# The block loads of a triangular inverse: issued earlier, in four parts, with one copy moved to VectorE and one root moved to the end

## The chip, the cores and the metric

The kernel runs on one core of a Trainium2 chip. The metric is the device time of one execution in microseconds (us). Lower is better. Engines are named as in the profile: PE (TensorE, with PEld for its weight loads), DVE (VectorE), ACT (ScalarE), POOL (GpSimd), SP (SyncE, which here issues DMAs; SPq is its queue).

## The reference

The reference is a network of four layers, each with an attention-like part and a feed-forward part. The change touches only the attention part of the last layer, a chunked gated delta rule with 32 value heads (two to each of 16 key heads) over 512 tokens:

```python
L = -jnp.matmul(kbc, jnp.swapaxes(kc, -1, -2), precision=prec) * decay
L = jnp.where(tri_incl, 0.0, L)
attn = solve_triangular(eye - L, jnp.broadcast_to(eye, L.shape), lower=True)
v_intra = jnp.matmul(attn, vbc, precision=prec)
k_cumdecay = jnp.matmul(attn, kbc * jnp.exp(g_cum)[..., None], precision=prec)
# then over the chunks of a head, in order:
a_i = jnp.matmul(q_i, jnp.swapaxes(k_i, -1, -2), precision=prec) * dm_i
v_new = v_i - jnp.matmul(kcd_i, state, precision=prec)
out_i = jnp.matmul(q_i * jnp.exp(g_i)[..., None], state) + jnp.matmul(a_i, v_new)
new_state = state * jnp.exp(g_last)[..., None, None] + jnp.matmul(k_scaled_T, v_new)
# and on the output:
xf = core * silu(z)
var = jnp.mean(xf * xf, axis=-1, keepdims=True)
out = (xf * jax.lax.rsqrt(var + EPS) * norm_weight) @ W_out
```

What matters here is the inverse of a unit triangular matrix for each chunk and head, and the normalisation (the root of a mean square) of each chunk's output.

## The kernel before

The last layer's attention is the function `delta_and_looked_up`, with one program for each engine, and semaphores between them. The kernel uses chunks of 128 tokens. Its main loop has 64 iterations w: 16 key heads times 4 chunks. An iteration works on four problems at once (`PR` = 4: two batches times two value heads). w % 4 is the chunk in the head.

The work is staged over several iterations. In iteration w the engines do, for different w: the scores and the triangular matrix v0 of w+2, the inverse of w (its joins of 32-wide and 64-wide blocks), the state's step of w-1, and the normalisation and output projection of w-2.

The inverse starts from 16x16 blocks on the diagonal, eight in each of the four problems, which are inverted by forward substitution on POOL (`substitute`, 14 steps of a multiplication and an addition on 32 partitions). The blocks lie across the partitions of v0, so they go through DRAM: `store_v0` (L1978) writes all of v0 (256 KB) to `v_dram`, `load_blocks` (L1988) reads the diagonal blocks twice into POOL's layout, as z16 (which the substitution turns into the result) and l16. `store_t` (L1983) and `load_t` (L1997) take the result back through `t_dram` into `t_narrow`, which DVE widens (`widen`, `turn_wide`, L2762, L2769) for PE's `join_a`. `load_off` (L2005) copies off-diagonal blocks from v0.

All of these DMAs are issued by SP, in the order in which its program is written, each behind its waits. In SP's iteration w it is: weights of a later head, `load_gates(w+4)`, `store_v0(w+2)`, `store_t(w+1)`, `load_blocks(w+2)`, `load_t(w+1)`, `load_off(w+2)`. The waits that matter: `store_v0` waits for DVE's v0, `store_t` for the end of a substitution, `load_blocks` for the store of v0 to land, `load_t` for the store of the result.

POOL also computes the inverse root for the normalisation (`root`: an addition and a power on 128x4 elements). `root(w-3)` stands inside `substitute(w)`, ahead of its step 12 of 14. It waits for ACT's squares (`square`, L2507). Behind it come ACT's `normed` (L2515; in every fourth iteration DVE's, L2805) and PE's transposes `turn_out` (L2251), in which the normalised rows are turned for the projection.

PE's iteration w starts with `join_a(w)` (L2128, matmuls of L2136), then `close_b(w-1)`, `make_scores(w+2)` (which DVE's `make_v0(w+2)`, L2740, waits for), a part of the projections of a later head, `close_a(w)`, `join_c(w-1)`, a second part, `turn_out(w-2)`, `join_b(w)`, and the state's matmuls. The inverse grows in the PSUM bank BZ. Its lower right halves are copied out by ACT in `copy_half` (L2476), behind `close_b`. DVE's iteration starts with `close_wa(w)`, then `make_v0(w+2)`, `make_far`, `make_at` and `make_qg`.

## Time and profile before

| | us |
|---|---|
| median of 3 runs | 2035.2 (2030.88 to 2038.93) |
| the profiled execution, its own time | 2038.93 |
| its span, first to last instruction | 2037.1 |
| PE busy | 1814.5 (89%) |
| DVE busy | 1318.8 (65%) |
| ACT busy | 1110.4 (55%) |
| POOL busy | 853.1 (42%) |

Busy times are shares of the whole span. The loop that the change touches is the last part of it. The stretch from 945.5 to 1907.6 us is used below as its steady state: it is from PE's start of iteration 2 to its start of iteration 58. An engine's idle time says little by itself. What counts is which wait ends last.

### The profile page before, as it was taken

The numbers are of one execution on the slowest core, as the hardware profiler recorded it, in microseconds if no ns is written. First come the engines' busy times: TensorE is split into PE (matmuls) and PEld (weight loads), VectorE is DVE, ScalarE is ACT, GpSimd is POOL, SyncE is SP. The second block draws the span as 40 slices with busy tenths as digits, with TensorE's granted clock in tenths as the row PEclk, the third lists the DMA queues.
The fourth block names the chain that finished last, engine by engine and source line by source line (L and its number), as shares of the span: only waits on it lengthen the run. The fifth ranks groups of instructions, "written<-read, shape, count | busy, mean of one in ns | idle before, by whom it ended". The sixth has DMA issues, their size and how long they took to land.

```text
span 2037.1 us, 46106 instructions
## 1 busy us (share of the span) xinstructions
PE 1814.5 (89%) x16855; PEld 1192.1 (59%) x16855; DVE 1318.8 (65%) x2778; ACT 1110.4 (55%) x3015; POOL 853.1 (42%) x2131
## 2 busy tenths in 40 slices
PE   7799997877899896898999999998999999999876
PEld 5422565432243574346777777766777777776765
DVE  2544564695578433627787778777787887777642
ACT  2366232215321452526776777776777777767743
POOL 0521222223100330115655565666666666565550
PEclk7899999998999797998999999999999999999987
DMA  5035433110010632203222223222222232222210
GB/s 135 22 108 163 106 48 52 51 62 1 1 44 14 172 115 85 48 11 60 54 63 47 59 50 66 53 57 52 52 65 59 52 65 54 59 51 50 47 26 21
DMA packets 246494, 122.30 MB, mean 60 GB/s; under 512 B 138272, under 2 KB 234016, under 8 KB 246016
## 3 DMA queue, kind: packets, MB, share of 16 engines
q1 hardware_dynamic: 240320, 109.06, 22.3%
q0 software_dynamic: 5952, 10.29, 2.3%
q8 instruction: 137, 2.24, 0.5%
q14 instruction: 85, 0.70, 0.1%
HBM read 87.90 MB, written 37.65 MB: 62 GB/s over the span
## 4 chain that ended last, share of the span: by engine, by line
PE 22%; POOL 17%; ACT 9%; issue 5%; DMA 4%; DVE 2%; SPq 1%; POOLq 0%; ACTq 0%; DVEq 0%
POOL a_z L2669 7%; POOL a_term L2665 6%; DMA a_l<-a_v_dram 4%; PE ps L2062 3%; PE ps L2268 3%; PE ps L2072 3%; POOL a_rstd L2652 2%; PE ps L2299 2%; ACT a_sq L2512 2%; PE ps L2220 2%; PE ps L2208 1%; PE ps L2258 1%; ACT a_v_new L2504 1%; ACT L2443 1%; PE ps L2238 1%
## 5 line engine op out<-in xcount | busy, mean ns | idle before, releaser
L2669 POOL TENSOR_TENSOR a_z<-a_z,a_term 32x14 f32<-32x14 f32 (+6 forms) x896 | 298.9, 334 | 70.2
L2665 POOL TENSOR_TENSOR a_term<-a_z,a_l 32x14 f32<-32x14 f32 (+6 forms) x896 | 278.7, 311 | 65.5
L2062 PE MATMUL ps<-all_xn,a_w_qkv 128*128 128x512 f32 x512 | 247.7, 610 | 0.0
L2693 DVE SCALAR_TENSOR_TENSOR a_qkv<-a_raw,a_taps,a_qkv 128x512 f32<-128x512 f32 x300 | 207.6, 741 | 0.0
L2659 POOL MEMSET a_z<- 32x16 f32 x64 | 7.7, 120 | 334.8 <-DMA a_l<-a_v_dram 334.8
L2072 PE MATMUL ps<-a_w_z,all_xn 128*128 128x256 f32 x512 | 135.3, 412 | 0.3
L2062 PEld LDWEIGHTS ps<-all_xn,a_w_qkv 128*128 128x128 f32 x512 | 93.0, 193 | 72.8 <-issue 67.5
L2268 PE MATMUL ps<-a_out_t,a_w_out 128*128 128x256 f32 x512 | 130.8, 401 | 0.8 <-ACT a_out_t L2529 0.8
L2268 PEld LDWEIGHTS ps<-a_out_t,a_w_out 128*128 128x128 f32 x512 | 106.1, 208 | 18.6 <-ACT a_out_t L2529 1.2
L390 POOL DMA_INDIRECT f_rows<-a_row,a_slots x32 | 35.3, 1104 | 184.6 <-DVE a_of_tile L380 139.1
L2072 PEld LDWEIGHTS ps<-a_w_z,all_xn 128*128 128x128 f32 x512 | 100.8, 204 | 17.7 <-ACT a_out_t L2529 2.0
L2258 PE MATMUL ps<-a_ident,a_xnorm 128*128 128x128 f32 x256 | 43.0, 294 | 73.8 <-ACT a_xnorm L2522 44.5
L2744 DVE SCALAR_TENSOR_TENSOR a_v<-ps,a_gates,a_decay 128x128 f32<-128x128 f32 x256 | 72.0, 344 | 54.9 <-PE ps L2108 54.9
L2504 ACT ACTIVATE a_v_new<-ps,a_gates 128x128 f32<-128x128 f32 x256 | 73.0, 368 | 53.5 <-PE ps L2220 51.7
L2417 ACT ACTIVATE a_raw<-ps 128x512 f32<-128x512 f32 x128 | 75.5, 592 | 45.9 <-PE ps L2062 42.1
L2791 DVE SCALAR_TENSOR_TENSOR a_rest<-ps,a_gates,a_v_row 128x128 f32<-128x128 f32 x192 | 54.1, 344 | 69.6 <-PE ps L2208 69.6
L2258 PEld LDWEIGHTS ps<-a_ident,a_xnorm 128*128 128x128 f32 x256 | 29.8, 148 | 110.0 <-issue 109.8
L850 POOL DMA_INDIRECT f_sums<-a_y,a_xs x23 | 36.1, 1569 | 136.4 <-ACT a_y L799 133.4
L2529 ACT ACTIVATE a_out_t<-ps,a_nw 128x512 f32<-128x512 f32 x64 | 44.0, 687 | 83.4 <-PE ps L2258 83.4
L630 PE MATMUL ps<-a_w,a_xt 128*128 x184 | 86.6, 593 | 0.6 <-ACT a_xt L779 0.6
L2839 DVE TENSOR_TENSOR all_x<-all_x,ps 128x512 f32<-128x512 f32 x64 | 44.0, 687 | 60.0 <-PE ps L2268 60.0
L2458 ACT ACTIVATE a_v_row<-ps 128x512 f32<-128x512 f32 x64 | 38.1, 596 | 81.2 <-PE ps L2119 81.2
(344 smaller groups left out, 4615.0 us busy)
## 6 DMA issues: line engine op xcount, KB each, us to landing
a_gc_rows<-a_g_dram SPq DMA_DIRECT2D x64, 256.0 KB, 4.8
a_v_dram<-a_v SPq DMA_DIRECT2D x64, 256.0 KB, 2.4
a_w<-in_f_w SPq DMA_DIRECT2D x24, 512.0 KB, 4.6
a_w_qkv<-in_a_w SPq DMA_DIRECT2D x16, 512.0 KB, 4.0
a_w_z<-in_a_w SPq DMA_DIRECT2D x16, 256.0 KB, 2.9
a_w_out<-in_a_wo SPq DMA_DIRECT2D x16, 256.0 KB, 3.2
a_v_off<-a_v SPq DMA_DIRECT2D x256, 4.0 KB, 1.8
a_xs<-f_rows SPq DMA_DIRECT2D x25, 130.0 KB, 2.0
```

The costliest lines, as they stand in the source:

```text
L630: mm = pe.matmul(ps[:, bank + i % 2, :], xt[:, i % 2, k, :], w[:, bass.ds(e, 1), first + k * FF:first + (k + 1) * FF], start=k == 0, stop= ...
L2062: mm = pe.matmul(ps[:, to, :], w_qkv[:, k, mt * P:(mt + 1) * P], xn[:, k, b * T:(b + 1) * T], start=k == 0, stop=k == KC - 1)
L2072: mm = pe.matmul(ps[:, to, i * 256:(i + 1) * 256], xn[:, k, tt * P:(tt + 1) * P], w_z[:, k, :], start=k == 0, stop=k == KC - 1)
L2258: mm = pe.transpose(bank(BR)[:, r, :], xnorm[:, r, :], ident[:, :])
L2268: mm = pe.matmul(bank(BO)[:, B * m:B * (m + 1), :], w_out[:, v, m * P:(m + 1) * P], out_t[:, v::VPK, :], start=v == 0, stop=v == VPK - 1)
L2417: act.activation(raw[:, mt, b, TAPS - 1:], ps[:, of, :], ACT.Copy).then_inc(raw_ready, 1)
L2504: act.activation(v_new[:, r, :], bank(BR)[:, r, :], ACT.Copy, scale=gate(K_BETA, w, r)).then_inc(vnew_ready, 1)
L2665: pool.tensor_tensor(term[:, 0:j, j + 1:], z[:, 0:j, j:j + 1].broadcast_to([HP, j, n]), rows[:, j:j + 1, j + 1:].broadcast_to([HP, j, n]), ...
L2669: pool.tensor_tensor(z[:, 0:j, j + 1:], z[:, 0:j, j + 1:], term[:, 0:j, j + 1:], ALU.add).then_inc(sub_step, 1)
L2693: step = dve.scalar_tensor_tensor(to, rows, tap, to, ALU.mult, ALU.add)
L2744: dve.scalar_tensor_tensor(v0[:, w % 4, r, :], bank(BK)[:, 2 * (r // VPK) + 1, :], gate(K_NBETA, w, r), decay[:, r, :], ALU.mult, ALU.mult ...
L2791: dve.scalar_tensor_tensor(rest[:, r, :], bank(BR)[:, r, :], gate(K_NEG, w, r), v_row[:, w % 4, r, :], ALU.mult, ALU.add).then_inc(rest_re ...
```

## The change

1. `v_dram` is laid out with the four problems' rows side by side, so that `store_v0` writes 2 KB in a row for each partition. Before, it wrote four rows of 512 B.
2. `load_blocks` therefore needs one DMA for each problem and each target: eight DMAs on 8 partitions each, in place of two on 32.
3. On SP, `load_blocks(w+2)` goes ahead of `store_t(w+1)`, and `load_off(w+2)` ahead of `load_t(w+1)`.
4. On POOL, `root` leaves the substitution and stands behind it.
5. Of ACT's copy of the lower right halves, the two problems of the first batch go to DVE (`copy_z_half`), behind `close_wa` and ahead of `make_v0`. It waits for both of ACT's copies. PE's `close_a` of the next iteration, `close_c` and `solve` wait for it.

```diff
-    PITCH = SB * P + SB
-    v_dram = nc.dram_tensor("a3_v_dram", (2, PR * NB * PITCH), F32).ap()
+    PITCH = SB * PR * P + SB
+    v_dram = nc.dram_tensor("a3_v_dram", (2, NB * PITCH), F32).ap()
...
                 def store_v0(w):
                     sp.wait_ge(v0_ready, PR * (w + 1))
-                    rows = v_dram[w % 2, :].rearrange("(r x) -> r x", r=PR)[:, 0:P * P]
-                    sp.dma_start(rows.rearrange("r (p c) -> p r c", p=P), v0[:, w % 4, :, :]).then_inc(v0_stored, 16)
+                    sp.dma_start(v_dram[w % 2, 0:P * PR * P].rearrange("(p r c) -> p r c", p=P, r=PR),
+                                 v0[:, w % 4, :, :]).then_inc(v0_stored, 16)
...
                 def load_blocks(w):
                     sp.wait_ge(v0_stored, 16 * (w + 1))
                     if w >= 1:
-                        sp.wait_ge(l_loaded, 32 * w)
-                    blocks = v_dram[w % 2, :].rearrange("(p x) -> p x", x=PITCH)[:, 0:SB * P].rearrange(
-                        "p (j c) -> p j c", j=SB)[:, :, 0:SB]
-                    for to in (z16, l16):
-                        sp.dma_start(to[:, w % 2, :].rearrange("p (j c) -> p j c", j=SB), blocks).then_inc(l_loaded, 16)
+                        sp.wait_ge(l_loaded, 128 * w)
+                    blocks = v_dram[w % 2, :].rearrange("(b x) -> b x", b=NB)[:, 0:SB * PR * P].rearrange(
+                        "b (j r c) -> b j r c", j=SB, r=PR)
+                    for r in range(PR):
+                        for to in (z16, l16):
+                            sp.dma_start(to[r * NB:(r + 1) * NB, w % 2, :].rearrange("b (j c) -> b j c", j=SB),
+                                         blocks[:, :, r, 0:SB]).then_inc(l_loaded, 16)
...
                     if made(w + 2):
                         store_v0(w + 2)
+                    if made(w + 2):
+                        load_blocks(w + 2)
                     if made(w + 1):
                         store_t(w + 1)
                     if made(w + 2):
-                        load_blocks(w + 2)
+                        load_off(w + 2)
                     if made(w + 1):
                         load_t(w + 1)
-                    if made(w + 2):
-                        load_off(w + 2)
...
                     pe.wait_ge(wa_ready, w + 1)
                     if w >= 1:
+                        pe.wait_ge(zh_ready, w)
                         pe.wait_ge(t_far_ready, FAR * w)
...
                 def close_c(w):
 
                     pe.wait_ge(wc_ready, w + 1)
+                    pe.wait_ge(zh_ready, w + 1)
...
                         pe.wait_ge(rest_ready, PR * grown_before(w))
+                    pe.wait_ge(zh_ready, w + 1)
                     pe.wait_ge(inv_ready, w + 1)
...
-                    act.activation(inv[SECOND, w % 2, :, SECOND], bank(BZ)[SECOND, :, SECOND],
+                    act.activation(inv[SECOND, w % 2, NEAR:, SECOND], bank(BZ)[SECOND, NEAR:, SECOND],
                                    ACT.Copy).then_inc(th_ready, 1)
...
                 def substitute(w):
 
-                    LATE = SB - 4
-                    pool.wait_ge(l_loaded, 32 * (w + 1))
+                    pool.wait_ge(l_loaded, 128 * (w + 1))
...
-                        if j == LATE and made(w - 3):
-                            root(w - 3)
...
                     if made(w + 2):
                         substitute(w + 2)
-                    elif made(w - 1):
+                    if made(w - 1):
                         root(w - 1)
...
+                def copy_z_half(w):
+                    dve.wait_ge(th_ready, 2 * (w + 1))
+                    dve.tensor_copy(inv[SECOND, w % 2, 0:NEAR, SECOND],
+                                    bank(BZ)[SECOND, 0:NEAR, SECOND]).then_inc(zh_ready, 1)
...
                     if made(w):
                         close_wa(w)
+                    if made(w - 1):
+                        copy_z_half(w - 1)
                     if made(w + 2):
                         make_v0(w + 2)
```

SP's DMAs in one iteration before, from the load of the gates' rows (gc_rows) on. v_dram is the store of v0, z and l are the blocks' loads, t_dram and t_narrow the result's store and load, v_off the off-diagonal blocks:

```order
L1975 DMA a_gc_rows<-a_g_dram 128x2x256
L1981 DMA a_v_dram<-a_v 128x4x128
L1985 DMA a_t_dram<-a_z 32x256
L1995 DMA a_z<-a_v_dram 32x16x16
L1995 DMA a_l<-a_v_dram 32x16x16
L2001 DMA a_t_narrow<-a_t_dram 128x4x16
L2010 DMA a_v_off<-a_v 16x4x16 x4
```

The same iteration of SP with the change:

```order
L1980 DMA a_v_dram<-a_v 128x512
L1996 DMA a_z<-a_v_dram 8x16x16
L1996 DMA a_l<-a_v_dram 8x16x16
L1996 DMA a_z<-a_v_dram 8x16x16
L1996 DMA a_l<-a_v_dram 8x16x16
L1996 DMA a_z<-a_v_dram 8x16x16
L1996 DMA a_l<-a_v_dram 8x16x16
L1996 DMA a_z<-a_v_dram 8x16x16
L1996 DMA a_l<-a_v_dram 8x16x16
L1985 DMA a_t_dram<-a_z 32x256
L2012 DMA a_v_off<-a_v 16x4x16 x4
L2003 DMA a_t_narrow<-a_t_dram 128x4x16
```

The loads of the blocks stand between the store of v0 and that of the result, and the load of the result is the last of the row, behind the four of v_off.

POOL before, the end of a substitution with the root (a_var and a_rstd) in it, and the start of the next one (the memset):

```order
L2669 TENSOR_TENSOR a_z<-a_z,a_term 32x11x4
L2650 ISA
L2650 TENSOR_SCALAR a_var<-a_sums 128x4
L2652 TENSOR_TENSOR a_rstd<-a_var,a_half 128x4
L2665 TENSOR_TENSOR a_term<-a_z,a_l 32x12x3
L2669 TENSOR_TENSOR a_z<-a_z,a_term 32x12x3
L2665 TENSOR_TENSOR a_term<-a_z,a_l 32x13x2
L2669 TENSOR_TENSOR a_z<-a_z,a_term 32x13x2
L2665 TENSOR_TENSOR a_term<-a_z,a_l 32x14
L2669 TENSOR_TENSOR a_z<-a_z,a_term 32x14
L2659 MEMSET a_z 32x16
```

And with the change:

```order
L2671 TENSOR_TENSOR a_z<-a_z,a_term 32x11x4
L2667 TENSOR_TENSOR a_term<-a_z,a_l 32x12x3
L2671 TENSOR_TENSOR a_z<-a_z,a_term 32x12x3
L2667 TENSOR_TENSOR a_term<-a_z,a_l 32x13x2
L2671 TENSOR_TENSOR a_z<-a_z,a_term 32x13x2
L2667 TENSOR_TENSOR a_term<-a_z,a_l 32x14
L2671 TENSOR_TENSOR a_z<-a_z,a_term 32x14
L2655 ISA
L2655 TENSOR_SCALAR a_var<-a_sums 128x4
L2657 TENSOR_TENSOR a_rstd<-a_var,a_half 128x4
L2663 MEMSET a_z 32x16
```

The root stands between two substitutions, with all of the steps ahead of it.

## Rows read from the trace of the kernel before

**Rows 1.** The page, part 4: the chain that ended last, by engine and by line.

```profile
PE 22%; POOL 17%; ACT 9%; issue 5%; DMA 4%; DVE 2%; SPq 1%; POOLq 0%; ACTq 0%; DVEq 0%
```

**Rows 2.** Busy time by engine in one stretch (window, length, busy us, PEclk, DMA share, GB/s).

```profile
945.50:1907.60 962.10, 908.87 (x11933) 697.40 (x11931) 748.05 (x1779) 699.77 (x2157) 590.64 (x1742) 0.98 0.26 56
```

**Rows 3.** Waits, 945.5 to 1907.6 us: engine, line, releaser, total us, times, longest.

```profile
POOL a_z L2659 <- DMA a_l<-a_v_dram: 214.6, 56, 4.9
...
PE ps L2258 <- ACT a_xnorm L2522: 26.1, 29, 2.1
...
PE ps L2258 <- DVE a_xnorm L2811: 22.3, 14, 2.7
```

**Rows 4.** Timeline of POOL, one substitution: start, us, line, operation, [idle before <- releaser].

```profile
1407.32 0.11 POOL L2659 MEMSET a_z<- 32x16 f32 x1 [4.18 <-DMA a_l<-a_v_dram]
...
1417.30 1.02 POOL L2652 TENSOR_TENSOR a_rstd<-a_var,a_half 128x4 f32<-128x4 f32 x1
...
1420.72 0.61 POOL L2669 TENSOR_TENSOR a_z<-a_z,a_term 32x14 f32<-32x14 f32 x1
```

**Rows 5.** Timeline of PE, iterations 28 to 33: first instructions of join_a (L2136), turn_out (L2258).

```profile
1393.63 0.42 PE L2136 MATMUL ps<-a_t_wide,a_v_off 32*32 32x32 f32 x28
...
1402.31 0.63 PE L2258 MATMUL ps<-a_ident,a_xnorm 128*128 128x128 f32 x4 [2.01 <-ACT a_xnorm L2522]
...
1409.88 0.42 PE L2136 MATMUL ps<-a_t_wide,a_v_off 32*32 32x32 f32 x28
...
1419.26 0.63 PE L2258 MATMUL ps<-a_ident,a_xnorm 128*128 128x128 f32 x4 [2.68 <-DVE a_xnorm L2811]
...
1429.15 0.23 PE L2136 MATMUL ps<-a_t_wide,a_v_off 32*32 32x32 f32 x4
...
1454.01 0.30 PE L2258 MATMUL ps<-a_ident,a_xnorm 128*128 128x128 f32 x1 [0.57 <-ACT a_xnorm L2522]
...
1463.93 0.26 PE L2136 MATMUL ps<-a_t_wide,a_v_off 32*32 32x32 f32 x7
...
1478.45 0.34 PE L2136 MATMUL ps<-a_t_wide,a_v_off 32*32 32x32 f32 x17
```

**Rows 6.** Timeline of SP's DMA issues, iterations 28 and 30: start, us, line, transfer.

```profile
1396.61 0.36 SPq L1981 DMA_DIRECT2D a_v_dram<-a_v  x1
1403.17 0.33 SPq L1985 DMA_DIRECT2D a_t_dram<-a_z  x1
1403.60 0.37 SPq L1995 DMA_DIRECT2D a_z<-a_v_dram  x1
1404.01 0.49 SPq L1995 DMA_DIRECT2D a_l<-a_v_dram  x1
...
1405.08 2.51 SPq L2010 DMA_DIRECT2D a_v_off<-a_v  x4
...
1431.02 0.37 SPq L1975 DMA_DIRECT2D a_gc_rows<-a_g_dram  x1
```

**Rows 7.** Timeline of DVE: v0 in c0, widen in c0, v0 in c2.

```profile
1395.45 1.13 DVE L2744 SCALAR_TENSOR_TENSOR a_v<-ps,a_gates,a_decay 128x128 f32<-128x128 f32 x4 [1.00 <-PE ps L2108]
...
1407.53 0.34 DVE L2764 TENSOR_TENSOR a_t_wide<-a_t_narrow,a_side 128x128 f32<-128x128 f32 x1 [0.24 <-DMA a_t_narrow<-a_t_dram]
...
1430.98 1.13 DVE L2744 SCALAR_TENSOR_TENSOR a_v<-ps,a_gates,a_decay 128x128 f32<-128x128 f32 x4 [1.00 <-PE ps L2108]
```

**Rows 8.** Timeline of ACT: the halves' copy in c0 and c2, and normed in c0.

```profile
1394.69 0.38 ACT L2480 ACTIVATE a_inv<-ps 64x256 f32<-64x256 f32 x1
...
1400.89 1.28 ACT L2522 ACTIVATE a_xnorm<-a_xf,a_rstd 128x128 f32<-128x128 f32 x4 [2.18 <-POOL a_rstd L2652]
...
1431.61 0.38 ACT L2480 ACTIVATE a_inv<-ps 64x256 f32<-64x256 f32 x1
```

**Rows 9.** The line of the store of v0 (L1981), 945 to 1908 us, 56 DMAs.

```profile
DMA to landing us min/median/max: 2.3/2.4/4.7
```

**Rows 10.** The line of the blocks' loads (L1995), 945 to 1908 us, 112 DMAs.

```profile
DMA to landing us min/median/max: 1.8/2.4/3.9
```

More of the change, by code:

```diff
@@ L1890, in delta_and_looked_up @@
             "wa_psum", "wa_ready", "a_psum", "za_ready", "tb_ready", "wb_psum", "wb_ready", "b_psum")
-        (th_ready, wc_psum, wc_ready, c_psum, inv_ready) = sems(
-            "th_ready", "wc_psum", "wc_ready", "c_psum", "inv_ready")
+        (zh_ready, th_ready, wc_psum, wc_ready, c_psum, inv_ready) = sems(
+            "zh_ready", "th_ready", "wc_psum", "wc_ready", "c_psum", "inv_ready")
         (ks_psum, rest_ready, x_psum, vnew_ready, o_psum, ds_psum, state_ready) = sems(
```

## The prediction

> **What bounds the kernel now.** I read the page first, then the delta stage in its steady stretch. The page's chain spends 17% of the span on POOL (GpSimd) and 4% on one DMA, `a_l<-a_v_dram` [rows 1]. The stage runs 64 iterations w of 17.2 us, four to a head, here called c0 to c3 by w % 4. From the start of iteration 2 to that of iteration 58 it takes 962.1 us, 14 heads, so 68.7 us a head, with PE busy for 94% of it at a granted clock of 0.98 [rows 2]. So two things share the bound. PE has little idle time, and nearly all of it stands in one place: before `turn_out` (L2258), 26.1 + 22.3 = 48.4 us, because the normalised rows are late, copied by ACT or, in c1, by DVE [rows 3]. Without that wait a head would take 68.7 - 48.4/14 = 65.2 us. And POOL waits 214.6 us, 3.8 us an iteration, for the blocks of the next substitution [rows 3].
>
> Why the rows are late is seen in one iteration. POOL's memset opens a substitution at 1407.32, the power of `root` (L2652) starts at 1417.30, and the last addition ends at 1421.33: 14.0 us of POOL work, with root inside it [rows 4]. DVE then normalises and PE turns at 1419.26, 0.94 us after the power's end at 1418.32 [rows 4, 5]. The substitution could not begin sooner, since SP issues the loads of the blocks only after the store of the last result: 1403.17, 1403.60 and 1404.01, and POOL restarts at 1407.32 [rows 4, 6]. End to end that is 4.2 + 14.0 = 18.2 us where POOL is the bound, and less where it waits for PE's side.
>
> **The change, part by part.** *The loads go ahead of the store.* What POOL waited for (3.8 us an iteration) no longer starts from its own end but from v0. What is late next is a longer chain. v0(w+2) is finished by DVE 2.95 us after PE starts iteration w: PE starts at 1393.63, the four v0 operations end at 1395.45 + 1.13 = 1396.58, and SP stores at once, at 1396.61 [rows 5 to 7]. From there it runs: store, loads, the whole substitution of w+2, `root(w-1)`, the normalised rows, and PE's `turn_out(w-1)` in iteration w+1. From that turn PE needs 9.9 us to the start of the next iteration where it turns in c1 (1419.26 to 1429.15) or in c3 (1454.01 to 1463.93) [rows 5], and then 2.95 us to the next v0. So this chain closes over two iterations: their sum cannot be less than chain + 9.9 + 2.95.
>
> *One load becomes four (eight DMAs for two).* The new DMAs have 8 partitions; no row shows that shape. An issue takes 0.37 or 0.49 us for today's loads, and four `v_off` DMAs take 2.51 us, 0.63 each [rows 6]. I take 0.49 + 0.04 of gap, the second of two loads behind each other, as six or seven of the eight will be; bounds 0.41 and 0.67 with the gap. Seven issues stand ahead of the last: 3.7 us (2.9 to 4.7). Below nothing is excluded, since the eight issue in sequence on SP. A load of today lands in 1.8/2.4/3.9 us, minimum, median and maximum [rows 10]; I take the median 2.4, since each DMA has a quarter of the pieces but the last follows seven others.
>
> *The store is in 2 KB rows instead of 512 B.* Today it lands in 2.3/2.4/4.7 us [rows 9]. I take 2.4 in c0. The lower bound is 1.8, the smallest landing of the much smaller load [rows 10]. In c2 the `gc_rows` load goes out at 1431.02, right ahead of the store [rows 6]; there I take 2.9, a fifth of the way to the slowest.
>
> The Trainium skill, page "DMA: Bandwidth & Descriptors", section "Anatomy of one DMA — SWDGE (gpsimd) path", gives a DMA some 2.0 us fixed plus its bytes at 436 GB/s, an estimate of 2.6 us for the store and 2.0 us for a load. The trace's 2.4 and 2.4 bear the fixed part out; by the page's figures a chain would be 0.2 us shorter and the result 6 us lower.
>
> *root leaves the substitution and follows it.* POOL's work stays 14.0 us in all, but the power ended 1418.32 - 1407.32 = 11.0 us after the memset and now ends after all 14.0: +3.0 us on the chain to `turn_out` [rows 4]. For the substitution itself this is a gain of the wait for the squares, but its result is not urgent.
>
> *DVE takes half of a copy from ACT.* ACT's copy (L2480) gets shorter by about a tenth of a us, and DVE gets one of about 0.3 us that waits for ACT's two copies. Behind it on DVE queue v0, and with it PE's part 1, and the store. In c0 ACT's copy starts at 1394.69 and would be through at about 1395.0; DVE then ends its copy at 1395.3, ahead of the v0 start at 1395.45, hidden by the wait for PE's scores [rows 7, 8]. In c2 ACT is late: its copy starts at 1431.61 and ends near 1431.9, so v0 starts near 1432.2 and not at 1430.98 [rows 7, 8]: +1.2 us on the chain that begins in c2. If ACT's copy were early there too, this term is nothing.
>
> *load_off goes ahead of load_t, and both behind the eight loads.* Worked out as a rival below, since here the chain is longer.
>
> **Sum.** Chain from v0 of c0 to the turn in c1: store 2.4 + issue 3.7 + landing 2.4 + handovers 0.2 + POOL 14.0 + rows to PE 0.94 = 23.65 us. With 9.9 + 2.95 this makes c0 + c1 = 36.5 us. From v0 of c2 to the turn in c3 the rows go through ACT's four operations, from 1400.89 to the turn at 1402.31, so 1.45 us with the handover instead of 0.94 [rows 5, 8]. That makes 24.15, + 0.5 for the store, + 1.2 for the late v0, + 12.85 = 38.7 us. A head is 75.2 us, against 68.7: +6.5. It does not matter in which of the two iterations of a pair PE stalls. Besides the 14 heads of the stretch there are two iterations before it, without a turn, and six behind it and the tail, which I count as one head more: 15 heads, +97 us. The sum stands on an execution of 2038.9 us (span 2037.1); the median of the runs is 3.7 us lower and I add to that: 2035.2 + 97 = 2133 us.
>
> With all the cheap bounds (store 1.8 in both pairs, issue 2.9, landing 1.8) c0 + c1 is 34.5 us and c2 + c3 is 36.2: 70.7 us a head, +30 us, 2065. On the dear side 1.0 more for each store, 1.0 for issue and 0.6 for landing make +2.6 a chain: +78 us, 2211.
>
> **The rivals.**
> (A) *Faster.* POOL's 214.6 us of waits go and PE's 48.4 us at `turn_out` with them: 65.2 us a head, -3.5, 15 times -52: 1983 us. For it speaks that POOL is on the chain that ends last and that the loads can go out at 3 us into the iteration where they now go out at 10. Place and price: it needs a pair of iterations in 32.6 us, so a chain of at most 32.6 - 12.85 = 19.8 us. Against it: POOL's 14.0 us are in it, and the DMA part would have to be 4.7 us, where I count 8.5 and the cheap ends make 6.5.
> (B) *No change; the SP queue binds instead.* Should the chain be short after all, `t_narrow` comes late. In c0: v0 at 2.95, store 2.4, eight issues 4.3, result stored by 10.1, four `v_off` issues 2.5, landing 2.4, so `widen` at 15.1 us, and the next iteration starts 2.3 us later as it does from 1407.53 to 1409.88 [rows 5, 7]: 17.4 us for an iteration that takes 14.5 where nothing is late (1463.93 to 1478.45) [rows 5]. 65.2 + 2.9 + part of the late v0 = 68.7 or a little more: 2035 to 2045 us. In my forecast c0 may be this long, and c1 is shorter for it.
> (C) *Slower by more, through the clock.* The granted clock is 0.98 in the stretch [rows 2], so about 19 us of its 962 are lost to the 1.2 GHz level. PE's wait at the turn grows from 3.5 us a head to about 10, in gaps of some 3 to 5 us. If the loss grows with it, it is 54 us, +35: 2168. By the Trainium skill, page "TensorE: Matmul & The Clock Gate", section "HAM oscillation — how this bites in real kernels", waits for data that leave PE idle bring it back at the low clock; the 0.98 agrees that this is already so now and then.
>
> **Chances.** Forecast 0.66, C 0.20, B 0.05, A 0.09. The range reaches from the cheap bounds, 2065, to 2200, beyond C and nearly to the dear side. It leaves out A and B (0.14) and the last few per cent above. A measurement of this kernel tells about 0.5%, 10 us, from no change: faster 0.09 (A), same 0.05 (B), slower 0.86 (forecast and C).
>
> **What would show it.** The waits before POOL's memset (L2659) should not go away but shrink only where they were longest, and be released by the last of eight loads, which is issued 8.5 to 10 us into the iteration. The wait of PE at `turn_out` should grow from 48 to about 140 us in the stretch, in c1 and c3, and hardly in c0 and c2. The power of `root` should start right behind the last addition, some 7 us into c1 and c3. v0 in c2 should start 1.2 us later than in the other three. The loads' issue time says which end of the bounds holds. I am wrong if the eight loads are through by 8 us into an iteration, if the 14.0 us of POOL shrink without root in them, or if the turn comes on time while iterations of c0 are the ones that have grown.

## The result, and the profile after

The changed kernel takes 2094.9 us (median of 4 runs, 2085.1 to 2096.2), and the kernel before 2033.6 us beside it. The ratio is 1.0287, 95% interval 1.0249 to 1.0326, so the change costs 2.9%, some 58 us. The profiled execution took 2078.7 us, 39.7 us more than the profiled one of before. It is the fastest execution of the changed kernel, and the one of before is the slowest of that kernel's four here. So the traces show 39.7 us of the price. The other 19 us or so are in runs that left no trace, and for them there are only the ratios. The forecast was 2133 us, range 2065 to 2200. Direction and range held. The size was too large, and PE's new idle time does not stand where the forecast had it.

The page of the changed kernel, part 4, the chain that ended last, by engine and by line (of before: [rows 1]):

```profile
PE 20%; POOL 12%; DMA 8%; ACT 6%; SPq 6%; issue 5%; DVE 5%; POOLq 0%; DVEq 0%; ACTq 0%
POOL a_z L2671 5%; POOL a_term L2667 5%; DMA a_v_dram<-a_v 5%; SPq L1996 4%; PE ps L2273 3%; PE ps L2064 2%; PE ps L2074 2%; DMA a_l<-a_v_dram 2%; DVE a_v L2746 2%; SPq L2012 2%; PE ps L2304 2%; PE ps L2225 1%; PE ps L2212 1%; DMA a_t_narrow<-a_t_dram 1%; PE ps L2263 1%
```

POOL's share fell from 17% to 12%. In its place stands the way from v0 to POOL: the store of v0 (5%), SP's issue of the eight loads (L1996, 4%), then the issues of `v_off` (L2012) and the landing of `t_narrow`. SP's queue had 1% of the chain, and now has 6%.

Busy time by engine from PE's start of iteration 2 to that of iteration 58 (columns as in [rows 2]):

```profile
946.00:1945.30 999.30, 915.04 (x11931) 699.99 (x11930) 759.62 (x1835) 692.98 (x2153) 581.47 (x1738) 0.98 0.24 54
```

The 14 heads grew from 962.1 to 999.3 us, so 37.2 of the 39.7 us are here. PE is busy 6.2 us longer for the same matmuls, at a granted clock that reads 0.98 in both, and stands idle 31 us more (84.3 against 53.2 us).

The waits in that stretch (columns as in [rows 3]):

```profile
POOL a_z L2663 <- DMA a_l<-a_v_dram: 247.0, 56, 6.8
...
DVE a_t_wide L2766 <- DMA a_t_narrow<-a_t_dram: 89.8, 45, 4.6
...
PE ps L2138 <- DVE a_t_wide L2773: 27.3, 20, 2.5
...
PE ps L2263 <- ACT a_xnorm L2527: 26.2, 28, 2.2
...
PE ps L2263 <- DVE a_xnorm L2818: 17.0, 14, 2.1
...
PE ps L2064 <- DVE a_at L2737: 11.7, 19, 1.0
```

POOL's wait for its blocks, which the early loads were to shorten, grew from 214.6 to 247.0 us. POOL is busy a little less (581.5 us for 590.6) and the iterations are longer. PE's wait at `turn_out` fell a little in sum, 43.2 us against 48.4, but it moved: in c3 it is 19.7 us and was 3.7, in c1 17.0 for 22.3, and in c0 and c2 together 6.5 for 22.4. Two waits of PE are new. At `join_a` (L2138) it waits 27.3 us, 23.0 of them at the start of c1: DVE widens `t_narrow` too late, since it waited 89.8 us for that load to land. And at the projections of a later head (L2064) it waits 11.7 us, mostly in c2, for DVE's `make_at`, which stands behind `copy_z_half` and v0 in DVE's program. The two come to 39.0 us, and the 5.2 that the turn lost leave 33.8: a little more than the new idle time of 31.

In the table each row is the mean of 14 iterations of a kind, counted from PE's first matmul of `join_a`; P is the time to that of the next one. Each cell is after / before.

| | P | v0 ends | POOL's memset | `load_t` issued | widen starts | turn starts | turn to the end |
|---|---|---|---|---|---|---|---|
| c0 | 15.97 / 15.09 | 3.21 / 2.95 | 10.02 / 11.42 | 11.90 / 9.61 | 13.96 / 12.56 | 6.72 / 7.30 | 9.26 / 7.79 |
| c1 | 18.75 / 19.26 | 3.64 / 2.96 | 10.43 / 14.40 | 12.25 / 12.06 | 15.15 / 15.33 | 8.28 / 8.45 | 10.46 / 10.81 |
| c2 | 17.97 / 17.61 | 4.13 / 2.96 | 11.97 / 12.31 | 14.09 / 10.38 | 16.18 / 13.37 | 7.75 / 7.70 | 10.22 / 9.92 |
| c3 | 18.69 / 16.76 | 3.49 / 2.95 | 10.22 / 11.24 | 11.99 / 9.28 | 14.57 / 12.11 | 8.29 / 6.86 | 10.40 / 9.90 |
| sum | 71.38 / 68.72 | | | | | | |

The early loads do bring POOL forward, by 0.3 us in c2 and by 1.0 to 4.0 in the others. What stands behind them on SP's queue comes later: `load_t` goes out 2.3 to 3.7 us later in c0, c2 and c3, and with it DVE widens 1.4 to 2.8 us later. One iteration in detail, c0, which starts at 1345.12: SP's issues (start, duration, line, transfer), then POOL, DVE and PE.

```profile
1348.10 0.34 SPq L1980 DMA_DIRECT2D a_v_dram<-a_v  x1
1350.24 0.29 SPq L1996 DMA_DIRECT2D a_z<-a_v_dram  x1
1350.57 0.32 SPq L1996 DMA_DIRECT2D a_l<-a_v_dram  x1
...
1352.77 0.32 SPq L1996 DMA_DIRECT2D a_l<-a_v_dram  x1
1353.14 0.32 SPq L1985 DMA_DIRECT2D a_t_dram<-a_z  x1
1353.50 2.51 SPq L2012 DMA_DIRECT2D a_v_off<-a_v  x4
1356.11 0.54 SPq L2003 DMA_DIRECT2D a_t_narrow<-a_t_dram  x1
...
1354.38 0.12 POOL L2663 MEMSET a_z<- 32x16 f32 x1 [4.53 <-DMA a_l<-a_v_dram]
...
1366.47 1.03 POOL L2657 TENSOR_TENSOR a_rstd<-a_var,a_half 128x4 f32<-128x4 f32 x1
...
1358.10 0.29 DVE L2766 TENSOR_TENSOR a_t_wide<-a_t_narrow,a_side 128x128 f32<-128x128 f32 x1 [1.52 <-DMA a_t_narrow<-a_t_dram]
...
1360.08 0.45 PE L2138 MATMUL ps<-a_t_wide,a_v_off 32*32 32x32 f32 x32 [0.85 <-DVE a_t_wide L2773]
...
1368.42 0.63 PE L2263 MATMUL ps<-a_ident,a_xnorm 128*128 128x128 f32 x4 [1.62 <-DVE a_xnorm L2818]
```

The eight issues begin when the store has landed and take 2.9 us. The result of the last substitution was ready before them: POOL had idled 4.53 us at 1354.38, so it had ended substitution and root by about 1349.9, and the result's store was issued at 1353.14, straight behind the eight. Then come the four of `v_off`, and `t_narrow` only 3.0 us later. PE pays twice in the next iteration: 0.85 us at its start, for `t_wide`, and 1.62 us at the turn, for the rows.

### The profile page after: what moved, and what is told of

Read it like the earlier page. It is cut to its first block, busy times and chain, and to the rows that moved or that the text cites. A ratio compares the mean times of both kernels' runs of the same rounds, so it can differ in the third digit from the quotient of the medians.

```text
span 2076.8 us, 46618 instructions
## 1 busy us (share of the span) xinstructions
PE 1819.2 (88%) x16855; PEld 1193.7 (57%) x16855; DVE 1332.9 (64%) x2842; ACT 1104.7 (53%) x3015; POOL 843.5 (41%) x2131
## 4 chain that ended last, share of the span: by engine, by line
PE 20%; POOL 12%; DMA 8%; ACT 6%; SPq 6%; issue 5%; DVE 5%; POOLq 0%; DVEq 0%; ACTq 0%
POOL a_z L2671 5%; POOL a_term L2667 5%; DMA a_v_dram<-a_v 5%; SPq L1996 4%; PE ps L2273 3%; PE ps L2064 2%; PE ps L2074 2%; DMA a_l<-a_v_dram 2%; DVE a_v L2746 2%; SPq L2012 2%; PE ps L2304 2%; PE ps L2225 1%; PE ps L2212 1%; DMA a_t_narrow<-a_t_dram 1%; PE ps L2263 1%
## 5 line engine op out<-in xcount | busy, mean ns | idle before, releaser
L2667 POOL TENSOR_TENSOR a_term<-a_z,a_l 32x14 f32<-32x14 f32 (+6 forms) x896 | 284.4, 317 | 70.3
L2671 POOL TENSOR_TENSOR a_z<-a_z,a_term 32x14 f32<-32x14 f32 (+6 forms) x896 | 280.6, 313 | 70.2
L2064 PE MATMUL ps<-all_xn,a_w_qkv 128*128 128x512 f32 x512 | 248.6, 612 | 11.7 <-DVE a_at L2737 11.7
L2064 PEld LDWEIGHTS ps<-all_xn,a_w_qkv 128*128 128x128 f32 x512 | 93.2, 194 | 86.2 <-issue 82.2
L2273 PEld LDWEIGHTS ps<-a_out_t,a_w_out 128*128 128x128 f32 x512 | 106.8, 209 | 18.9 <-ACT a_out_t L2534 1.2
L2263 PE MATMUL ps<-a_ident,a_xnorm 128*128 128x128 f32 x256 | 43.2, 295 | 69.4 <-ACT a_xnorm L2527 44.4
L2798 DVE SCALAR_TENSOR_TENSOR a_rest<-ps,a_gates,a_v_row 128x128 f32<-128x128 f32 x192 | 54.1, 344 | 70.4 <-PE ps L2212 70.0
L2766 DVE TENSOR_TENSOR a_t_wide<-a_t_narrow,a_side 128x128 f32<-128x128 f32 x64 | 20.3, 318 | 101.3 <-DMA a_t_narrow<-a_t_dram 101.3
L2527 ACT ACTIVATE a_xnorm<-a_xf,a_rstd 128x128 f32<-128x128 f32 x192 | 61.1, 390 | 44.6 <-POOL a_rstd L2657 44.6
```

Of the source, the lines that this page charges most:

```text
L2064: mm = pe.matmul(ps[:, to, :], w_qkv[:, k, mt * P:(mt + 1) * P], xn[:, k, b * T:(b + 1) * T], start=k == 0, stop=k == KC - 1)
L2263: mm = pe.transpose(bank(BR)[:, r, :], xnorm[:, r, :], ident[:, :])
L2273: mm = pe.matmul(bank(BO)[:, B * m:B * (m + 1), :], w_out[:, v, m * P:(m + 1) * P], out_t[:, v::VPK, :], start=v == 0, stop=v == VPK - 1)
L2527: act.activation(xnorm[:, r, :], xfs[:, w % 2, r, :], ACT.Copy, scale=rstd[:, r:r + 1]).then_inc(xnorm_ready, 1)
L2667: pool.tensor_tensor(term[:, 0:j, j + 1:], z[:, 0:j, j:j + 1].broadcast_to([HP, j, n]), rows[:, j:j + 1, j + 1:].broadcast_to([HP, j, n]), ...
L2671: pool.tensor_tensor(z[:, 0:j, j + 1:], z[:, 0:j, j + 1:], term[:, 0:j, j + 1:], ALU.add).then_inc(sub_step, 1)
```

## The experiments

The letters in the expectations are theories: where the price lies (Q SP's queue, R the root, V the v0 that DVE's copy makes late), that a part is hidden (H) or costs nothing (N), and whether prices of single edits add up (S) or two limits lie side by side (T). In the early loads alone C stands for a collision of transfers. Ratios are to the kernel before; 1% is 20.3 us. "Head" is the sum of the four mean P, from one profiled execution. The lists of waits in this section are of 946 to 1880 us. In the changed kernel PE waits 39.7 us at the turn, 25.8 at `join_a` and 11.7 at L2064 in that stretch, and in the kernel before 45.7 us at the turn.

### From the changed kernel, one part undone

**The old layout and the two loads again** (the store writes its old rows too), with everything else as changed:

```diff
-    PITCH = SB * PR * P + SB
+    PITCH = SB * P + SB
...
-                    for r in range(PR):
-                        for to in (z16, l16):
-                            sp.dma_start(to[r * NB:(r + 1) * NB, w % 2, :].rearrange("b (j c) -> b j c", j=SB),
-                                         blocks[:, :, r, 0:SB]).then_inc(l_loaded, 16)
+                    for to in (z16, l16):
+                        sp.dma_start(to[:, w % 2, :].rearrange("p (j c) -> p j c", j=SB), blocks).then_inc(l_loaded, 16)
```

> The changed kernel with parts 1 and 2 undone: v_dram in its old layout, two loads on 32 partitions in place of eight on 8. All else stays. Theory Q (the SP queue): eight issues of about 0.36 us become two of about 0.43, so the last load goes out 2.0 us sooner and the load of t_narrow too, from 12.0 to about 10 us into an iteration. DVE's wait for t_narrow (89.8 us in the stretch) goes nearly away, the turn in c1 and c3 comes about 1.5 us sooner, and the kernel gains 35 to 55 us on the changed one (2040 to 2060). Theory V (the late v0 through the DVE copy is what costs): gain at most 15 us. Theory R (root behind the substitution costs): the turn still comes late, gain about 15 to 25 us.

Measured: 1.0017 (0.9987 to 1.0046), 2034.9 us. The head is 68.4 us. That one part is worth 2.7%, nearly the whole price of the change. The waits:

```profile
POOL a_z L2661 <- DMA a_l<-a_v_dram: 166.0, 55, 5.3
...
DVE a_t_wide L2764 <- DMA a_t_narrow<-a_t_dram: 26.2, 31, 2.7
```

Both fall together, POOL's from 230.1 and DVE's from 84.3 us in the same stretch: the six issues that are gone stood ahead of both loads. PE's wait at `join_a` falls from 25.8 to 0.6 us, and that at the turn only from 39.7 to 35.0.

**No copy on DVE**: ACT copies all of the halves, and `zh_ready` is gone.

```diff
-                    act.activation(inv[SECOND, w % 2, NEAR:, SECOND], bank(BZ)[SECOND, NEAR:, SECOND],
+                    act.activation(inv[SECOND, w % 2, :, SECOND], bank(BZ)[SECOND, :, SECOND],
...
-                    if made(w - 1):
-                        copy_z_half(w - 1)
```

> The changed kernel with part 5 undone: ACT copies all four halves again, DVE none. Theory V: v0 in c2 is finished 2.99 us into the iteration instead of 4.1, and in c3 at 3.0 instead of 3.5; both chains that begin at v0 get 1.1 and 0.5 us shorter, so 1.6 to 2.6 us a head, 25 to 40 us gained (2055 to 2070). Theory Q: the queue is what costs, v0 only shifts it; gain 10 to 20 us. If DVE's copy helped ACT: a loss.

Measured: 1.0215 (1.0167 to 1.0263), 2076.4 us. By the ratios the copy costs 0.7% here, some 15 us, but the intervals overlap, and the two profiled executions show no gain (14 heads in 998.6 us and in 999.3). v0 in c2 ends at 2.96 us again and not at 4.13, and in c3 at 3.03 and not 3.49.

**The root inside the substitution again**:

```diff
+                    LATE = SB - 4
...
+                        if j == LATE and made(w - 3):
+                            root(w - 3)
...
-                    if made(w - 1):
+                    elif made(w - 1):
                         root(w - 1)
```

> The changed kernel with part 4 undone: root stands again ahead of step 12 of 14 in the substitution. Theory R: the power ends some 2 us sooner after the memset where the turn waits for it (c3: root at 5.24, c1: at 5.49), PE's wait at turn_out falls from 43 to about 20 us, gain 20 to 35 us (2060 to 2075). Theory Q: c0 and c2 are held by t_narrow and c3 and c1 follow from the late v0, so that a sooner turn only makes the wait for t_narrow longer; gain under 12 us.

Measured: 1.0159 (1.0110 to 1.0208), 2065.9 us. The root behind costs 1.3%, 26 us. The waits say what took its place:

```profile
DVE a_t_wide L2769 <- DMA a_t_narrow<-a_t_dram: 126.5, 51, 5.3
...
PE ps L2138 <- DVE a_t_wide L2776: 38.6, 22, 4.7
...
PE ps L2263 <- DVE a_xnorm L2821: 6.6, 13, 1.1
PE ps L2263 <- ACT a_xnorm L2527: 5.4, 14, 0.4
```

At the turn PE waits 12.0 us in place of 39.7, so the chain through the root no longer decides there. But at `join_a` it waits 38.6 us in place of 25.8, and at L2064 17.8 in place of 11.7: with the root's chain shorter, the late `t_narrow` is the next limit.

**`load_t` ahead of `load_off` again**:

```diff
+                    if made(w + 1):
+                        load_t(w + 1)
                     if made(w + 2):
                         load_off(w + 2)
-                    if made(w + 1):
-                        load_t(w + 1)
```

> The changed kernel with one half of part 3 undone: load_t(w+1) ahead of load_off(w+2) again; the loads of the blocks stay ahead of store_t. Theory Q: load_t goes out at about 10.1 us (it now waits for the store of the result to land, 1.5 us after 8.6) instead of 12.0; widen comes up to 1.8 us sooner, the wait for t_narrow falls from 89.8 to under 25 us, gain 20 to 35 us (2060 to 2075). Theory R or V: nothing but 0 to 8 us.

Measured: 1.0380 (1.0329 to 1.0430), 2107.3 us, 0.9% slower still. Every theory missed this. The window of the 14 heads and PE's waits in it:

```profile
946.00:1969.00 1023.00, 936.42 (x11928) 717.92 (x11927) 760.62 (x1835) 696.27 (x2157) 589.69 (x1751) 0.95 0.23 53
```

```profile
PE ps L2263 <- ACT a_xnorm L2527: 36.4, 26, 2.9
PE ps L2263 <- DVE a_xnorm L2818: 28.8, 12, 2.9
PE ps L2064 <- DVE a_at L2737: 8.6, 14, 0.6
PE ps L2138 <- DVE a_t_wide L2773: 1.9, 3, 0.8
```

The wait at `join_a` is gone, as meant, and c0 is shorter: 14.35 us and not 15.97. But c1 is 20.60 and not 18.75, since the turn in c1 comes from a chain that `load_t` does not shorten: what PE no longer waits at the start, it waits at the turn. That alone would be no change. Over 946 to 1880 us the four waits above sum to 75.7 us, and the same four to 77.2 in the changed kernel. The 23.7 us of the window come on top of that, and 21.4 of them are PE's busy time, for the same count of matmuls, with the granted clock at 0.95 in place of 0.98. Behind the turn, c1 took 11.52 us and not 10.46, and c3 11.19 and not 10.40: 1.9 us a head, 26 in 14. So the time went to the 1.2 GHz level. By the clock records of the traces PE had that level for 99.0 us of these 14 heads, in 23 stretches, and in the changed kernel for 44.4 us in 12. Each of the 23 begins during, or less than 2 us behind, a wait of PE of 2.1 to 3.4 us at the turn of c1, c2 or c3. No run changes these waits alone, so that they bring the fall about is read from where they stand. The longest single wait does not decide it: with the root inside PE had one of 4.7 us, and its busy time is 909.0 us at 0.98. It is what rival C described, at another size. The Trainium skill, page "TensorE: Matmul & The Clock Gate", section "HAM oscillation — how this bites in real kernels", has waits for data bring PE back at the low clock; this trace agrees with the 0.95 beside the longer waits.

**Both**: the root inside, and `load_t` ahead.

> The changed kernel with root inside the substitution again and load_t ahead of load_off again; eight loads and DVE's copy stay. Theory T (two bounds side by side: the chain over root, and t_narrow's late load; either alone keeps the other's gain): now both are eased, so the wait at turn_out falls in c1 and c3 and the wait for t_narrow is gone too; a head falls from 71.4 to about 67 us, 2015 to 2040 us. Theory S (each part adds its own cost): e3 gave 26 us and e4 lost 19, so about 7 us gained on the changed kernel, 2080 to 2090.

Measured: 0.9893 (0.9858 to 0.9927), 2009.5 us, 3.9% below the changed kernel, some 80 us. The single edits had given -26 and +19, together -7. So prices of single edits do not add here. Two limits lie side by side, the root's chain and `t_narrow`, and taking one away hands the stall to the other. Over 14 heads PE stands idle 40.0 us for 84.3, and is busy 891.8 us for 915.0, at a granted clock of 1.00, so a third of the gain is the clock's:

```profile
DVE a_t_wide L2769 <- DMA a_t_narrow<-a_t_dram: 46.0, 46, 3.5
...
PE ps L2263 <- DVE a_xnorm L2821: 12.3, 13, 1.1
PE ps L2263 <- ACT a_xnorm L2527: 10.1, 21, 1.2
```

PE's wait at `join_a` is 5.4 us now (it was 25.8), and that at the turn is 22.4 us. This kernel, with the eight loads and the copy on DVE, is 1.1% faster than before.

### From the kernel before, one part alone

**Only the loads ahead of the store** (two DMAs, the root inside, ACT's copy):

```diff
                     if made(w + 2):
                         store_v0(w + 2)
+                    if made(w + 2):
+                        load_blocks(w + 2)
                     if made(w + 1):
                         store_t(w + 1)
-                    if made(w + 2):
-                        load_blocks(w + 2)
```

> The kernel before with one thing changed: SP's load_blocks(w+2) ahead of store_t(w+1), with the old layout and two loads; load_t stays ahead of load_off, root inside, ACT's copy whole. Theory T: the substitution starts some 8.5 us into an iteration instead of 11 to 14, the turn is on time but in c2 (squares), no wait for t_narrow; a head of 65.5 to 66.5 us against 68.7, so 1985 to 2005 us. Theory H (the transfer was hidden anyway: PE's own work and the squares set the pace): 2020 to 2035. Theory C (the early loads collide with other transfers): slower than before.

Measured: 0.9801 (0.9771 to 0.9830), 1992.6 us, the fastest of all kernels here. The head is 65.4 us; the prediction had 65.2 for one without the wait at the turn. That the two agree is luck: 18.9 of the 48.4 us at the turn are still there, and what they leave open is filled by the clock. The window, PE's and POOL's waits, and the chain of the page by engine:

```profile
945.60:1860.90 915.30, 889.84 (x11930) 686.86 (x11929) 750.84 (x1779) 698.70 (x2157) 593.80 (x1744) 1.00 0.27 59
```

```profile
POOL a_var L2650 <- ACT a_sq L2512: 112.3, 43, 5.0
POOL a_z L2659 <- DMA a_l<-a_v_dram: 89.0, 55, 3.0
...
PE ps L2258 <- ACT a_xnorm L2522: 15.1, 15, 2.4
...
PE ps L2258 <- DVE a_xnorm L2811: 6.2, 13, 0.5
```

```profile
PE 39%; ACT 11%; DVE 4%; issue 3%; POOL 2%; DMA 1%; POOLq 0%; ACTq 0%; DVEq 0%; SPq 0%
```

This kernel's 14 heads end at 1861.6 us; over them POOL's wait for the blocks is 87.4 us, where it was 214.6, and POOL left the chain (2% for 17%). It is now so early that it waits 108.9 us for the squares. PE is idle 25.5 us of the 915.3, where it was 53.2. Of the 46.8 us saved, 27.7 are that idle time, and 19.0 are PE's busy time for the same matmuls, with the granted clock at 1.00 for 0.98. The clock records have no stretch at 1.2 GHz here, and 34.1 us of them in the 14 heads before. So a wait taken from PE was paid back with two thirds again by the clock.

**Only the root behind**, in the order of before:

```diff
-                        if j == LATE and made(w - 3):
-                            root(w - 3)
...
-                    elif made(w - 1):
+                    if made(w - 1):
                         root(w - 1)
```

> The kernel before with only root moved behind the substitution. Theory R: POOL's loop is as long as before, but the power comes 2.3 to 3.0 us later in it, so the turn is late by that in c3, c0 and c1: 35 to 90 us slower than before (2070 to 2120). Rival: POOL no longer stops in the substitution for the squares, the substitution ends sooner by what it gained, and the two cancel: within 10 us of before.

Measured: 0.9983 (0.9962 to 1.0004), 2026.9 us: no price. POOL no longer stops in the substitution for the squares, so its result is stored at 3.5 to 5.7 us into the iterations and not at 7.3 to 10.5, and since the loads stand behind that store here, they go out earlier too. This pays for the later root.

```profile
POOL a_z L2658 <- DMA a_l<-a_v_dram: 171.0, 56, 4.6
...
PE ps L2258 <- DVE a_xnorm L2808: 20.3, 14, 2.3
PE ps L2258 <- ACT a_xnorm L2522: 17.9, 21, 3.2
```

**Only the copy on DVE**, in the order of before (ACT copies the other two problems, and PE waits for both, as in the change):

```diff
+                    if made(w - 1):
+                        copy_z_half(w - 1)
                     if made(w + 2):
                         make_v0(w + 2)
```

> The kernel before with only half of ACT's copy moved to DVE. v0 in c2 is finished at 4.2 us instead of 2.99, but the loads of the blocks wait for POOL's end at 8.5 us there, so nothing hangs on v0: within 6 us of before (2025 to 2040). Theory V (the copy costs wherever it stands): 15 us slower, as its removal gave from the changed kernel.

Measured: 0.9933 (0.9909 to 0.9957), 2016.9 us. The copy alone makes the kernel 0.7% faster, which no theory had. v0 in c2 is late as ever (it ends at 4.2 us), but here the store has time. The window:

```profile
948.50:1893.20 944.70, 903.24 (x11931) 695.77 (x11930) 762.00 (x1835) 691.88 (x2157) 576.48 (x1741) 0.99 0.26 57
```

c0 is 1.0 us shorter than before and c3 0.3, c1 and c2 are as they were. The result in c2 is stored at 8.0 us into the iteration, not at 8.5, in c3 at 6.7 and not 7.3, and in c0 at 6.8 and not 7.8; PE's wait at the turn in c0 is 0.6 us in 14 heads and was 9.7. The copy also moves a wait in c2: PE waits 5.4 us at the turn there and not 12.7, and 8.9 us at L2064, where it did not wait before. All six kernels with the copy on DVE have that wait at L2064 (8.9 to 19.1 us), and none of the others has more than 0.6. Why the result is ready sooner stays open. POOL is busy 331 ns an instruction here and 339 before [rows 2], but that does not go with the copy: the other five kernels that have it lie at 335 to 342 ns, and the eight without it at 337 to 352. A candidate is which DVE operations run beside which of POOL's: the addition on 32x14 took 0.61 us in [rows 4] and 0.23 at the median of before's trace. The Trainium skill, page "SBUF — State Buffer", section "🔬 SBUF: two separate sides", has the two engines share a pair of ports that one of them holds for a whole instruction; no run here shows that this is the reason.

**Only the layout and the eight loads**, in the old order of SP (the store in the new rows):

```diff
+                    for r in range(PR):
+                        for to in (z16, l16):
+                            sp.dma_start(to[r * NB:(r + 1) * NB, w % 2, :].rearrange("b (j c) -> b j c", j=SB),
+                                         blocks[:, :, r, 0:SB]).then_inc(l_loaded, 16)
```

> The kernel before with only the new layout and the eight loads (parts 1 and 2), SP's order as before. The loads now stand on POOL's own loop. Theory Q (issue time on the queue is the price of the split): eight issues at about 0.36 us are 2.9 us where two were 0.9; the last part lands some 0.7 us sooner behind its issue than the 2.4 of the whole. So about 1.3 us more in each iteration in which POOL is the bound; that is 35 to 75 us slower than before (2065 to 2105). Theory H (the split is hidden, the store in 2 KB rows pays for it): within 10 us of before.

Measured: 1.0354 (1.0313 to 1.0395), 2101.1 us, the split alone costs 3.5%, 72 us. Six more issues of 0.36 us are 2.2 us in each of 64 iterations, 138 us if all of it were on the path. The price is half of that. Of the 59.2 us by which the 14 heads grew, 19.7 are PE's busy time, at a granted clock of 0.96.

```profile
POOL a_z L2661 <- DMA a_l<-a_v_dram: 245.7, 51, 6.2
...
DVE a_t_wide L2766 <- DMA a_t_narrow<-a_t_dram: 52.5, 39, 3.1
PE ps L2260 <- ACT a_xnorm L2524: 50.8, 38, 2.8
...
PE ps L2260 <- DVE a_xnorm L2813: 27.5, 13, 2.8
```

Here the loads stand behind the store of the result, as before, and nearly the whole delay goes to the turn: 78.3 us for 45.7. At `join_a` PE waits 3.3 us.

### From the early loads, one part added

The edits are those of the last groups, each made on the kernel with only the loads ahead.

**The layout and the eight loads:**

> The kernel of early loads alone (head of 65.4 us, 1993 us) with the new layout and the eight loads put back; root inside, no DVE copy, load_t ahead of load_off. Theory Q: the substitution starts some 1.3 us later (9.5 us) and t_narrow is loaded at 10.3 instead of 8.7 to 8.9, so widen comes 0.8 us late in c3 and c0: 0.5 to 1.5 us a head, 10 to 25 us slower than the early loads alone (2000 to 2018). Theory H: no more than 5 us.

Measured: 0.9859 (0.9818 to 0.9899), 2001.7 us. On these early loads, with the root inside and `load_t` first, the split costs 0.6%, 12 us, and not 72; the two intervals overlap a little.

**`load_off` ahead of `load_t`:**

```diff
                         store_t(w + 1)
+                    if made(w + 2):
+                        load_off(w + 2)
                     if made(w + 1):
                         load_t(w + 1)
-                    if made(w + 2):
-                        load_off(w + 2)
```

> The kernel of early loads alone (1993 us) with load_off ahead of load_t, as in the changed kernel; two loads, root inside, no DVE copy. Theory Q: store of the result at 6.8 us, four issues of v_off to 9.7, load_t at 9.7 instead of 8.8 and widen at 11.9 against 11.5: 0 to 12 us slower than the early loads alone (1993 to 2005), so the order of these two costs next to nothing once the queue holds two loads instead of eight.

Measured: 0.9838 (0.9791 to 0.9885), 1999.6 us: 0.4%, 8 us more than with the early loads alone, and the intervals overlap.

**The root behind:**

> The kernel of early loads alone (head of 65.4 us, 1993 us) with root behind the substitution; two loads, no DVE copy, load_t ahead of load_off. Theory R (once the loads are early, the chain v0, loads, whole substitution, root, turn decides, so the three steps ahead of root cost there what they did not cost in e7): the substitution starts at 8.3 us and lasts 11.7; the root is ready at 2.4 us in c3 and 3.6 in c0, no later than the squares, but at 6.0 in c1 instead of 3.7, behind c0's short 14.05 us. c1 grows by 0.8 to 1.5 us, the others by nothing: 10 to 25 us slower than the early loads alone (2003 to 2018). Theory N: as in e7 it costs nothing (within 5 us); then the 1.8% between e1 and e11 is the DVE copy's.

Measured: 0.9943 (0.9927 to 0.9960), 2020.1 us: 1.4%, 29 us more than with the early loads alone, a little over what was expected. In c1 the root's power starts at 6.2 us and not at 4.1, and the granted clock over its 14 heads (947.3 us) is back at 0.98.

```profile
PE ps L2258 <- DVE a_xnorm L2808: 18.6, 13, 2.3
PE ps L2258 <- ACT a_xnorm L2522: 18.2, 17, 3.9
```

PE waits 36.8 us at the turn, and 21.3 with the root inside.

| kernel | ratio | head, us |
|---|---|---|
| early loads alone | 0.980 | 65.4 |
| + `load_off` first | 0.984 | 65.6 |
| + eight loads | 0.986 | 66.1 |
| changed, root inside and `load_t` first | 0.989 | 66.6 |
| copy alone | 0.993 | 67.5 |
| + root behind | 0.994 | 67.7 |
| root behind alone | 0.998 | 67.4 |
| changed, two loads | 1.002 | 68.4 |
| changed, root inside | 1.016 | 70.4 |
| changed, no DVE copy | 1.022 | 71.3 |
| changed | 1.029 | 71.4 |
| eight loads alone | 1.035 | 73.0 |
| changed, `load_t` first | 1.038 | 73.1 |

The head before is 68.7 us. A head is read from one execution, and a ratio from several: the root behind alone has a head 1.3 us shorter than before at a ratio of 0.998. So a difference of a us in the last column is not by itself a result.

## Why the prediction was right in direction and too large in size

**The closed chain.** By the means of the table, the chain from v0 in c0 to the turn in c1 is 15.97 - 3.21 + 8.28 = 21.0 us (forecast 23.65), and from v0 in c2 to the turn in c3 it is 17.97 - 4.13 + 8.29 = 22.1 (forecast 24.65 with the dearer store). What PE does behind the turn took 10.5 and 10.4 us, not 9.9. c0 + c1 is 34.7 us for 36.5, and c2 + c3 36.7 for 38.7. That the chain decides does not follow from this sum, which would come out for any kernel. It is seen in the waits: POOL waits for the last load in all 56 iterations, the root stands right behind the substitution, and PE waits at the turn in all 14 c1 and in 12 of 14 c3. And with `load_t` first, where the wait at `join_a` is gone, PE waits as much as before at the two places together, as the forecast has it for a closed chain.

**The mis-sized terms.** In the iteration shown, the chain is 20.3 us for 23.65. Issue: a load of 8 partitions takes 0.28 to 0.33 us on the queue and the next starts 0.36 us after it; the sum had 0.53, and its cheap bound of 0.41 was too high as well. Seven are 2.5 us for 3.7. The queue's times for L1996 in the stretch (minimum, median, maximum in ns), both targets:

```profile
L1996 SPq DMA_DIRECT2D a_z<-a_v_dram x224: 269/319/677, 951.7 to 1936.3; - x112
L1996 SPq DMA_DIRECT2D a_l<-a_v_dram x224: 313/323/1068, 952.1 to 1936.7; - x112
```

Landing: the last load is issued at 1352.77 and POOL starts at 1354.38, 1.6 us for 2.4. POOL: from the memset at 1354.38 to the root's end at 1367.50 are 13.1 us for 14.0. So 1.2 for the issues, 0.8 for the landing and 0.9 for POOL: 2.9 of the 3.35 us. Over the 14 pairs c0 and c1 the means are 2.6 us for the seven issues, 1.9 for the landing, 12.9 for POOL, and 1.3 for the rows to PE, which the sum had at 0.94. The 14.0 us were those of one substitution in c0; before's trace has 14.1 us for those that begin in c0 but 12.5 for those that begin in c2, and the forecast took 14.0 for both. The store lands in 2.0/2.3/4.7 us ([rows 9] for before), so 2.4 was right for it.

**The step that failed.** PE's wait at the turn was to grow from 48 to about 140 us. It is 43.2. Some 53 us of the difference are the head's (71.4 us for 75.2, 14 times), by the terms above. Most of the rest is that PE stalls elsewhere: 27.3 us at `join_a` and 11.7 at L2064, where the forecast had nothing. It took `t_narrow`, rival B, as an alternative that holds if the chain is short. `widen` starts at 14.0 us into c0 (rival B had 15.1), and that is late for `join_a` of c1 in the same kernel in which the chain decides the turn. In the changed kernel this moves the stall and does not lengthen the pair: with `t_narrow` brought forward the turn takes it over and nothing is gained. Its own price shows when the root's chain is shortened: then `join_a` takes the stall (38.6 us in the list, for 25.8), and only with both done are 80 us gone. The chance of 0.05 for B priced it as an outcome. As a mechanism it was part of this one. The wait at L2064 is a cost of DVE's copy that the sum did not have: the copy delays not only v0 but also `make_at` behind it.

**What held.** The root starts right behind the last addition, 5.5 us into c1 and 5.2 into c3, its power 0.4 us later, where the forecast had some 7. PE's wait at the turn stands mostly in c1 and c3 (36.7 of the 43.2 us). v0 in c2 ends 1.2 us late (4.13 for 2.96) and in c0 only 0.3; in c1 and c3, where the forecast had nothing, it is 0.7 and 0.5 late. The last load is issued 7.65 us in in the iteration shown, and by the means at 8.1, 8.7, 10.3 and 8.5 us in c0 to c3, at or near the 8.5 to 10 of the forecast. One of its signs of being wrong came true in part: POOL's work shrank from 14.0 to 12.9 us in c0. The queue as the price was right: the eight issues make nearly all of it.

**What held only under a condition.** "The root behind is on the chain" is so with the loads early (29 us in one pair of kernels, 26 in the other), and costs nothing in the order of before, where the stop for the squares goes. Its 3.0 us were too much: from the memset in c0 to the power's end in c1 the root behind adds 2.2 us in the first pair and 1.8 in the other. That it does not matter in which iteration of a pair PE stalls is right for the sum of waits, but not for PE's clock: in the run with `load_t` first nearly the same sum of waits (84.7 us in 14 heads, for 82.2) went with 21 us more of busy time. Rival C, at 0.20, did not come in the changed kernel, whose clock stayed at 0.98, but its mechanism is in that run.

**Rival A.** It was right that about 65 us a head are to be had, and wrong about this change: it needs two issues and not eight, and the root where it was. The DMA part was to be at most 4.7 us. With two loads, early, it is 5.3 us in c0 (from v0's end at 2.95 to the memset at 8.29), the root inside keeps the chain short enough, and the head is 65.4.

## What to carry to other kernels

A DMA that is split into four costs its issues in sequence, and everything that stands behind it on that queue pays the same: count the issues ahead of each transfer that somebody waits for, not the bytes. Moving a load earlier hands the limit to the longer chain that now starts there, so check each other edit against that chain: the same root costs 1.4% with it and nothing without it. The same copy cost perhaps 0.7% in the changed kernel and was a gain of 0.7% alone. And where two limits lie close to each other, a single edit can show little or the wrong sign, as here with `load_t`: 19 us lost by itself, and 54 gained once the root is inside. So try them in pairs before dropping either.

## What the runs showed of the hardware

- The time of an issue on SP's queue does not go with the bytes. The store of 256 KB took 0.36 us [rows 6] and a copy of 4 KB for `v_off` 0.60 (the median of before's trace). A load of 8 partitions with a quarter of the pieces took 0.32 us, against 0.37 and 0.49 for 32 partitions [rows 6]. So four DMAs for one are three more issues for the queue, nearly at full price.
- A store of 256 KB in rows of 2 KB lands in 2.0/2.3/4.7 us and in rows of 512 B in 2.3/2.4/4.7 [rows 9]. The longer rows save 0.3 us at the minimum and 0.1 at the median, so there was little here to pay for six issues. The landing of the last small load, 1.6 us in the iteration shown, is below the 2.0 us of fixed cost that the Trainium skill, page "DMA: Bandwidth & Descriptors", section "Anatomy of one DMA — SWDGE (gpsimd) path", states for another way of issuing; for SP's queue the measured number decides.
- Over the same PE work, PE's busy time in 14 heads was 890 us at a granted clock of 1.00, 903 at 0.99, 909 and 915 at 0.98, 929 at 0.96 and 936 at 0.95. What a wait of PE costs beyond itself differs: 27.7 us less of idle time came with 19.0 us less of busy time in the early loads, and 2.4 us more of idle time with 21.4 more of busy time in the run with `load_t` first.
- PE fell to the 1.2 GHz level right behind its waits: in the changed kernel's 14 heads in 12 stretches, 44.4 us together, each beginning during or within 2.1 us behind a wait of 1.4 to 2.5 us, and with `load_t` first in 23 stretches, 99.0 us, behind waits of 2.1 to 3.4 us. In the early loads alone, whose longest wait in its 14 heads was 1.2 us, it did not fall.
